# Last experts: the first layer's product from high and low fp32r parts

## The edit

Each first-layer product becomes three fp32r products: high weights by high rows, high weights by low rows, low weights by high rows. The high part is the value rounded to fp32r, the low part the remainder rounded likewise. ScalarE makes the high weights after it has stored the slot's hidden values; VectorE makes the low weights, and both parts of the rows. The high weights take the place of the old copy, the low ones that of the normalised rows. ScalarE's loop is written out by parity. The second layer stays in fp32.

```diff
+        rows_at = nc.sbuf_base - 4 * TILES * D
...
-        w1_now = x_sb[:, :, :].rearrange("p (a c q) d -> p a c (q d)", a=2, c=C)
+        w1_now = [nc.alloc_sbuf_tensor_at(f"m1_w1_now_{n}", [P, 2, C, E1_FF], F32R, offset=at)[:, :, :, :] for n, at in (("hi", k["x_at"]), ("lo", rows_at))]
...
-        x_T = sb("x_T", [P, C, P])
+        x_T = [sb(f"x_T_{n}", [P, C, P], F32R) for n in ("hi", "lo")]
...
                     for f in range(F1):
                         for c in range(C):
-                            last = nc.tensor.matmul(bank[1 + f // 4][:, P * (f % 4):P * (f % 4 + 1)], w1_now[:, par, c, P * f:P * (f + 1)], x_T[:, c, :],
-                                                    start=c == 0, stop=c == C - 1)
+                            last = split_matmul(nc, bank[1 + f // 4][:, P * (f % 4):P * (f % 4 + 1)], [w[:, par, c, P * f:P * (f + 1)] for w in w1_now],
+                                                [x[:, c, :] for x in x_T], c == 0, c == C - 1)
...
+                def stage_w1_hi(j, par):
+                    e = expert(act, j)
+                    nc.scalar.copy(w1_now[0][:, par], w1[:, bass.ds(e, 1), :, :].rearrange("p e c f -> p (e c) f")).then_inc(w1_hi, 1)
...
+                for j in range(2):
+                    stage_w1_hi(j, j)
+                with act.Fori(0, (SLOTS - 2) // 2) as jp:
+                    for par in range(2):
+                        store_h(2 * jp + par, par)
+                        stage_w1_hi(2 * jp + par + 2, par)
...
                 def store_x(j):
                     dve.wait_ge(x_turned, j + 1)
-                    nc.vector.tensor_copy(x_T[:, :, :].rearrange("p c n -> p (c n)"), bank[0][:, 0:D]).then_inc(x_T_ready, 1)
+                    nc.vector.tensor_copy(x_T[0][:, :, :].rearrange("p c n -> p (c n)"), bank[0][:, 0:D]).then_inc(x_T_hi, 1)
+                    dve.wait_ge(x_T_hi, j + 1)
+                    remainder(nc.vector, x_T[1][:, :, :].rearrange("p c n -> p (c n)"), bank[0][:, 0:D], x_T[0][:, :, :].rearrange("p c n -> p (c n)")).then_inc(x_T_ready, 1)
 
                 def stage_w1(j, par, wait=False):
                     e = expert(dve, j)
                     if wait:
                         dve.wait_ge(up_mm, j - 1)
-                    nc.vector.tensor_copy(w1_now[:, par], w1[:, bass.ds(e, 1), :, :].rearrange("p e c f -> p (e c) f")).then_inc(w1_ready, 1)
+                    dve.wait_ge(w1_hi, j + 1)
+                    remainder(nc.vector, w1_now[1][:, par], w1[:, bass.ds(e, 1), :, :].rearrange("p e c f -> p (e c) f"), w1_now[0][:, par]).then_inc(w1_ready, 1)
```

More of the change, by code:

```diff
@@ L2672, in experts_1 @@
         rows = sb("rows", [P, TILES, D])
+        rows_at = nc.sbuf_base - 4 * TILES * D
+        assert rows_at == -(-rows_at // 32) * 32
         held_rows = sb("held_rows", [P, HELD, 2 * D])
@@ L2702, in experts_1 @@
             sem(n) for n in ("x_turned", "x_T_ready", "w1_ready", "up_mm", "h_T_ready", "down_mm", "y_ready"))
+        x_T_hi, w1_hi = sem("x_T_hi"), sem("w1_hi")
         QUADS = (SLOTS - 2) // HELD
@@ L2814, in _, with store_h @@
                 act.sem_inc(h_T_ready, 1)
-                with act.Fori(0, SLOTS) as j:
+                act.wait_ge(w1_loaded, 16 * E1)
+                act.wait_ge(rows_stored, 16 * 2 * ROUNDS)
+                def stage_w1_hi(j, par):
+                    e = expert(act, j)
+                    nc.scalar.copy(w1_now[0][:, par], w1[:, bass.ds(e, 1), :, :].rearrange("p e c f -> p (e c) f")).then_inc(w1_hi, 1)
+                def store_h(j, par):
                     e = expert(act, j)
@@ L2818, in _ @@
                     for f in range(F1):
-                        last = nc.scalar.activation(h_T[:, bass.ds(j % 2, 1), f, :].rearrange("p h n -> p (h n)"), bank[1 + f // 4][:, P * (f % 4):P * (f % 4 + 1)], ACT.Relu,
+                        last = nc.scalar.activation(h_T[:, par, f, :], bank[1 + f // 4][:, P * (f % 4):P * (f % 4 + 1)], ACT.Relu,
                                                     bias=b1[:, bass.ds(e, 1), f:f + 1].rearrange("p e f -> p (e f)"))
                     last.then_inc(h_T_ready, 1)
+                for j in range(2):
[4 more added lines that the diff above has]
+                        stage_w1_hi(2 * jp + par + 2, par)
+                for j in range((SLOTS - 2) // 2 * 2, SLOTS):
+                    store_h(j, j % 2)
+                    if j + 2 < SLOTS:
+                        stage_w1_hi(j + 2, j % 2)
             @block.vector
@@ L2987, in perceiver @@
         x_sb = ctx.enter_context(nc.sbuf_tensor("x_sb", [P, TILES, D], F32))
+        x_at = nc.sbuf_base - 4 * TILES * D
         k = constants(nc, ctx)
+        k["x_at"] = x_at
         with ExitStack() as held:
```

## The program it belongs to

```python
def _L1_ffn_ref(x, Wr, br, W1, b1, W2, b2):
    xt = x.reshape(-1, Hd)
    logits = xt @ Wr + br
    probs = jax.nn.softmax(logits, axis=-1)
    gate = jnp.max(probs, axis=-1)
    idx = jnp.argmax(probs, axis=-1)
    h1 = jnp.maximum(jnp.einsum('th,ehf->etf', xt, W1) + b1[:, None, :], 0.0)
    ye = jnp.einsum('etf,efh->eth', h1, W2) + b2[:, None, :]
    onehot = jax.nn.one_hot(idx, n_exp, dtype=xt.dtype)
    y = jnp.einsum('te,eth->th', onehot, ye) * gate[:, None]
...
x = x + _L1_ffn_ref(_layernorm(x, axis=-1), ...)
```

## Baseline

| | |
|---|---|
| median of 3 runs | 1865.29 us (1861.21 to 1868.25) |
| the profiled execution | 1867.45 us |
| its span | 1865.6 us |
| TensorE matmul busy, whole span | 1740.3 us (93%) |
| busy from 1720 to 1840 us: TensorE | 120 of 120 us |
| VectorE, same stretch | 42.6 us |
| ScalarE, same stretch | 35.5 us |
| granted TensorE clock, same stretch | 1.00 of full speed |

### One profiled run, no edit

How to read it: one execution, slowest core, us unless ns; L and a number is a source line. 1 busy time by engine, 2 the same in 40 slices (tenths; PEclk the granted TensorE clock), 3 DMA queues, 4 the chain that set the end, 5 groups by cost and what they waited for, 6 DMA issues and landing times. The chain is left out here.

```text
span 1865.6 us, 38178 instructions
## 1 busy us (share of the span) xinstructions
PE 1740.3 (93%) x13105; PEld 1520.3 (81%) x13106; DVE 1327.7 (71%) x3320; ACT 849.0 (46%) x1977; POOL 544.7 (29%) x617
## 2 busy tenths in 40 slices
PE   4999999999999999999999788999897999899997
PEld 3999999998999989997777677889554656598997
DVE  6888888888888888887477545589344488863332
ACT  3666666665666656665344234533232233312322
POOL 4111111111111111111244444554211455313432
PEclk8999999999999999999999899999899999989999
DMA  6122211211111221111000000000652300081110
GB/s 204 57 63 64 60 58 45 62 61 58 58 53 54 64 61 58 51 56 41 1 1 23 1 12 12 24 12 0 201 180 71 138 1 1 0 294 48 49 52 27
DMA packets 84716, 110.86 MB, mean 59 GB/s; under 512 B 10204, under 2 KB 62471, under 8 KB 84425
## 3 DMA queue, kind: packets, MB, share of 16 engines
q1 hardware_dynamic: 80890, 99.84, 17.1%
q0 software_dynamic: 2944, 8.13, 1.4%
q10 hardware_dynamic: 720, 0.79, 0.1%
HBM read 97.72 MB, written 7.21 MB: 56 GB/s over the span
## 5 line engine op out<-in xcount | busy, mean ns | idle before, releaser
L109 POOL TENSOR_SCALAR x_rstd<-x_mv 128x1 f32<-128x1 f32 (+1 forms) x71 | 19.1, 269 | 661.7 <-DVE x_mv L85 661.5
L494 ACT ACTIVATE x_e<-x_s_ps,x_neg_max 128x320 f32<-128x320 f32 x258 | 135.3, 527 | 131.3 <-DVE x_neg_max L604 129.7
L486 ACT CAST x_e_T_hi<-x_e_T_ps 128x384 fp32r<-128x384 f32 x256 | 110.3, 483 | 177.5 <-PE x_e_T_ps L333 177.5
L131 POOL TENSOR_TENSOR s_view<-s_view,s_view 128x512 fp32r<-128x512 f32 (+2 forms) x76 | 141.3, 1871 | 147.9 <-ACT s_view L1590 77.7
L345 PE MATMUL x_s_ps<-x_xn_T_hi,x_qk_hi 128*128 128x320 f32 x516 | 172.2, 334 | 7.4 <-DVE x_qk_lo L131 7.4
L123 PE MATMUL s_bank<-s_view,s_view 128*128 128x256 f32 (+1 forms) x488 | 159.5, 327 | 4.6 <-ACT s_view L1539 3.7
L345 PE MATMUL x_s_ps<-x_xn_T_hi,x_qk_lo 128*128 128x320 f32 x516 | 160.9, 312 | 0.0
L345 PE MATMUL x_s_ps<-x_xn_T_lo,x_qk_hi 128*128 128x320 f32 x516 | 160.6, 311 | 0.0
L126 PE MATMUL s_bank<-s_view,s_view 128*128 128x256 f32 (+1 forms) x488 | 154.3, 316 | 2.5 <-POOL s_view L131 2.5
L124 PE MATMUL s_bank<-s_view,s_view 128*128 128x256 f32 (+1 forms) x488 | 154.6, 317 | 0.0
L131 DVE TENSOR_TENSOR x_e_T_lo<-x_e_T_ps,x_e_T_hi 128x384 fp32r<-128x384 f32 x256 | 129.6, 548 | 23.0 <-ACT x_e_T_hi L486 23.0
(11 more groups left out here) (450 smaller groups left out, 4863.0 us busy)
## 6 DMA issues: line engine op xcount, KB each, us to landing
m_w<-L_ffn_W SPq DMA_DIRECT2D x16, 1024.0 KB, 11.5
x_wq_raw<-w SPq DMA_DIRECT2D x34, 256.0 KB, 3.4
x_wo<-w SPq DMA_DIRECT2D x33, 256.0 KB, 2.6
x_raw<-ctx SPq DMA_DIRECT2D x66, 128.0 KB, 2.0
x_wv<-w SPq DMA_DIRECT2D x32, 256.0 KB, 3.0
x_wk<-w SPq DMA_DIRECT2D x32, 256.0 KB, 2.8
x_keys_T<-ctx_T SPq DMA_DIRECT2D x4, 2048.0 KB, 9.6
x_rows<-ctx SPq DMA_DIRECT2D x4, 2048.0 KB, 15.8
```

The lines of the kernel that those rows point to most:

```text
L131: return eng.tensor_tensor(lo, x, hi.bitcast(F32), ALU.subtract)
L486: nc.scalar.copy(e_T[0][:, :, h, :], e_T_ps[:, h, 0:3 * P].rearrange("p (c n) -> p c n", c=3)).then_inc(e_T_hi, 1)
L494: nc.scalar.activation(e[:, h, :], s_ps[:, h, 0:ALLK], ACT.Exp, bias=neg_max[:, h:h + 1], accum_out=total[:, h:h + 1]).then_inc(exp_ready, 1)
```

## Forecast, written ahead of the run

TensorE was taken to set the time in the loop over 23 slots, so the first layer's cost there counts. Sum: 1865 + 43 (extra records) + 3 (exposed passes at the start) = 1911 us, range 1890 to 1935 us.

## Measured

Change in run time: +3.5%.

| | before | after |
|---|---|---|
| median of 4 runs | 1864.57 us | 1930.27 us (1927.58 to 1934.85) |
| ratio | 1 | 1.0347, 95% interval 1.0329 to 1.0366 |
| the profiled execution | 1867.45 us | 1927.58 us |
| its span | 1865.6 us | 1925.9 us |
| one slot of the loop (bias add to bias add) | 7.24 us | 9.62 us |

The kernel is 65.7 us slower. The last row runs from VectorE's instruction that makes the list of rows to its last one for slot 0 (1679.05 to 1700.88 us before, 1676.70 to 1711.71 us after).

A forecast was written before the change was run, and what follows sets the result against it.

The forecast's parts named there:

- main term: First layer on TensorE: 48 fp32r records instead of 32 at 0.117 us, 1.87 us more per slot, 43 us over 23 slots.
- The reason given: First layer on TensorE: below 256 columns a new 128x128 weight tile seems to set the pace, and every product brings one.
- The strongest way to the other side: First layer: fp32r weights load fast, 0.06 us a record, 0.8 us less per slot, 1849 us; chance about 0.11.
- the third case: First layer: narrow fp32r product takes a full fp32 one's passes, 0.233 us; layer 11.2 us, kernel some 2040 us; chance about 0.12.
- The passes stay hidden.: In the loop: ScalarE's rounding (at most 2.6 us) and VectorE's remainder (at most 2.9 us) stay well below a slot.
- some 3 us: Ahead of the first slot: rounding and remainder in sequence, exposed, where one copy of 1.23 us stood; some 3 us.

## Afterwards

### Why the prediction was right in its direction and main term, and wrong in what lies around it

Forecast were 1911 us and a range of 1890 to 1935 us; measured were 1930.27 us, 65.7 us or 3.5% above the kernel before. Direction and range held; the middle was 19 us short. That the range held the time is owed to its width: the wait in the loop (12 us) was not among its terms, nor was a slower clock at the start (8.4 us).

The main cause is the number of TensorE records, as forecast. The step was: 16 full products leave 32 records a slot, three fp32r products for each leave 48, and a record's pace, 0.117 us by the rows read, doesn't fall when its operands become fp32r. Measured are 0.112 us before and after (the 3.73 us divided by 32 for the forecast run to the end of the last record; from the first record to the transposes it is 3.58); the first layer went from 3.58 to 5.39 us, 23 x 1.81 = 42 us where 43 were forecast. With VectorE's steps in another order and TensorE's waits at the start filled, which removes the two other costs told below, the kernel was 42.8 us above the kernel before, and with only two products for each full one the layer was back at 3.60 us. The reason given, that a new weight tile of 128x128 sets the pace, held as well: with half the moving columns a record still took 0.114 us, with half the weights 0.061 us. The Trainium skill, "TensorE: Matmul & The Clock Gate", section "LDWEIGHTS (loading the stationary operand)", gives the load's time in ns as the stationary tile's columns over 1.2, which makes an estimate of 107 ns for 128 and 53 ns for 64. The runs come near it, with 112 to 114 ns and 61 ns a record.

The strongest way to the other side, fp32r weights loaded fast enough that the pace follows the columns, did not happen; nor did the third case, an fp32r product of fewer than 256 columns at the price of a full fp32 one (0.233 us; 0.112 us was measured).

The step that failed: "The passes stay hidden." The prediction compared each engine's sum of work with the length of a slot; VectorE's sum, some 4 us in 9.6, does fit. It did not follow the order. VectorE made the low weights behind the row parts, the row parts had to wait for the transposes, and the first layer that needs these weights comes right behind the second layer that follows those transposes. The low weights (2.29 us) were ready 0.10 us before the next first layer began, and TensorE stood still for 0.36 to 0.44 us in each slot, with some 0.6 us of the slot lost in all. With only VectorE's two steps exchanged the slot went from 9.62 to 9.01 us, and the kernel stood 52.9 us above the kernel before instead of 65.7. VectorE's old copy of 1.23 us fitted into the same place, so the order had cost nothing before. The Trainium skill, same page, table at its head, calls VectorE's queue strictly first in, first out; the trace agrees, since the remainder began 1.39 us after the cast of the transposed rows had begun, though the high part of its weights had been ready 7 us earlier.

The step that was mis-sized: "some 3 us" ahead of the first slot. From the list that names each slot's rows to the end of slot 0 the time grew from 21.8 to 35.0 us; two slots' extra records explain 3.6 of the 13.2 us. The passes themselves cost 1.2 us: the first slot's first layer began 6.86 us after the list instead of 5.63. Most of the other 8.4 us was the granted clock, which the prediction did not follow: TensorE stood still for 1.67 and 2.01 us ahead of the first two first layers, the granted clock fell to 0.50 (1.2 GHz) behind the first of these waits and stayed there for some 24 us, and these two first layers took 9.4 and 10.3 us instead of 5.4. With both waits filled with spare products the clock stayed at 1.00, that stretch took 25.0 us, and the kernel stood 51.5 us above the kernel before. The kernel before had waits of 0.52 and 2.39 us at the same places and lost only some 1.6 us by them (its second first layer took 5.21 us instead of 3.58); why the lower clock lasted so much longer after the change is not shown. The Trainium skill, same page, "Part 1: The HAM clock gate", says that the chip sets the clock by how busy TensorE has lately been; the kernels with and without the spare products differ in just that, and agree. A run with 64 moving columns does not fit it as the rows show TensorE: it was busy in all of a stretch of 40 us and the granted clock was 0.80 in the mean.

The extra records, the wait in the loop and the start make 42 + 12 + 9.6 = 64 us, against 65.7 us measured by the medians.

### What to carry to other kernels

Splitting an fp32 product into three of fp32r puts three records in the place of two, so it saves TensorE time only where an fp32 record takes more than one and a half times as long as an fp32r one. With 128 columns it cost 48 records for 32 at the same 0.112 us. With 256 columns the second layer's fp32 records take 0.226 us (3.62/16) and fp32r records elsewhere in this kernel 0.12 us from start to start, so three would take 0.36 us in place of 0.45; this is an estimate from these rows, and no run tried it. A pass that an engine has time for can still end last: follow it from what releases it to what waits for it, in the order of its engine, and exchange steps before giving it up. Where the first pass of a loop gets later, look at TensorE's granted clock behind the new idle time; two waits of 1.67 and 2.01 us cost 10 us together.

### What was not expected of the hardware

With 64 moving columns instead of 128, TensorE showed busy without a gap and yet the granted clock alternated between its two levels in the loop (0.80 in the mean from 1760 to 1800 us, 0.50 from 1805 to 1810 us, 1.00 from 1810.8 to 1816.3 us); the second layer, unchanged, took up to 6.04 us instead of 3.62, and the kernel, with less work, took 1959.43 us. It was one execution, and nothing was run to find the cause.

The profile put the wait for VectorE down to issue. Only exchanging VectorE's steps showed whose it was; the 0.10 us between the end of the remainder and the start of the first layer was the hint.
